# Cross-attention block: the first half of the context requested from two queues, in another order

## The chip, the cores and the metric

The program runs on the 8 cores of one Trainium2 chip, one batch element to each core, with no traffic between the cores. The metric is the device time of the slowest core in microseconds (us), the median of several runs. Each core has five engines that take their instructions in order: PE (TensorE, matrix products), ACT (ScalarE), DVE (VectorE), POOL (GpSimd) and SP (SyncE, which here only asks for transfers). They meet through semaphores. Transfers are asked for by an engine and carried out by the DMA engines that the core has.

## The reference

```python
def layer_norm(x, gamma, beta, eps=1e-05): ...
q = layer_norm(query, gq, betq);  c = layer_norm(context, gkv, betkv)
Q = (q @ Wq + bq) ...;  K = (c @ Wk + bk) ...;  V = (c @ Wv + bv) ...      # 16 heads of 32
attn = softmax(einsum('bhqd,bhkd->bhqk', Q, K) * HEAD_DIM ** -0.5)
out = einsum('bhqk,bhkd->bhqd', attn, V) ... @ Wo + bo
# the block
x = x + tanh(g_xattn[0]) * cross_attention(_layernorm(x), ctx_1024, ...)
x = x + tanh(g_ffn[0]) * ffn(_layernorm(x), W1, b1, W2, b2)   # weights rounded to -1, 0, 1 by their mean size; relu
```

For one core: 224 rows of `x`, 750 rows of context, width 512, hidden width 2048, all float32. The part that matters below is the context's layer norm: each of the 750 context rows needs its own mean and variance before anything else can be done with it.

## The kernel before

The work of each engine is a list of steps written out by hand: `SP_STEPS`, `PE_STEPS`, `ACT_STEPS`, `DVE_STEPS` and `POOL_STEPS` (lines 58 to 112). An engine walks its list in order, and a step that waits holds up all steps behind it on that engine. There is no planner.

**The context** lies in `ctx_raw` (in the trace this is the tile `work`) as 6 tiles of 125 rows by 512. Row `p` of tile `i` is context row `6p + i`. The first half is tiles 0 to 2, the second half tiles 3 to 5. A transfer over 125 rows is avoided: the 112 rows that divide by 16 (`DMA_ROWS`, "most") and the last 13 ("rest") are asked for apart. Six transfers bring the context, in five steps (lines 497 to 505): `ctx.0` is the last 13 rows of tiles 0, 1 and 2 (78 KB); `ctx.1`, `ctx.2`, `ctx.3` are the 112 rows of tile 0, 1, 2 (224 KB each); `ctx.4` is two transfers, the 112 rows and the 13 rows of tiles 3, 4 and 5 (672 and 78 KB). Each step has its own semaphore `ctx_loaded[i]`. `cols.0` (line 507) asks for the column constants, 22 KB. In the kernel before SP asks for all of them, then for `w.0` (first half of Wk), `x.0` and the other weights.

**What the engines do with it.** DVE starts with `pick.0`, then `cols.0` (lines 917 to 921: wait for the constants, four small operations on them), then `bn.0`, `bn.1`, `bn.2` (line 935: statistics of tiles 0, 1, 2), `ag.0` and `refine.0` (lines 941 to 944 and 482 to 488: mean and reciprocal deviation of the first half; POOL takes a power in between, line 1086), and `norm.0` (line 954). Then come `bn.3` to `bn.5`, `ag.1`, `refine.1` for the second half. The waits of `bn` are these:

```python
if i == 0:
    dve.wait_ge(ctx_loaded[0], 16)
dve.wait_ge(*((ctx_loaded[i + 1], 16) if i < TH else (ctx_loaded[TH + 1], 32)))
```

So `bn.0` needs the last 13 rows and tile 0, `bn.1` tile 1, `bn.2` tile 2, and `bn.3` all of the second half. `norm.0` is shared: ACT normalises tile 0 (line 813), POOL tile 1 (line 1092), DVE tile 2 (line 954), and they start when `refine.0` is done. PE then turns the tiles (line 603, `cx.0` to `cx.3`) and ACT lifts the turned tiles out of PSUM (line 829), which begins a long stretch of ACT and DVE work: splitting the turned context and the weights into two half-precision parts each (lines 319, 338, 453, 467), the products for the keys, values and queries (line 556), the scores (line 664) and the softmax (lines 692, 862, 983). PE begins with 70 small products (`warm.0`, line 589) that have no use but to keep it running.

ACT's list begins with `norm.0`. The first ACT instruction of the program is a load of its function table, which carries the line of `norm.0`.

Of the kernel before, what the change touches and what calls it, by code (L numbers as in the profile page):

```python
# [36 lines left out]
KT, KR = 6, 125  # L37
KH = NK // 2
TH = KT // 2
# [8 lines left out]
DMA_ROWS = KR // 16 * 16  # L48
# [7 lines left out]
SHIFT = 24.0  # L56

SP_STEPS = """
    ctx.0 cols.0 ctx.1 ctx.2 ctx.3 ctx.4 w.0 x.0 w.1 w.2 w.3 w.4 ff.0 gates.0 w.5 rows.0 ff.1 ff.2 w.6 ff.3 ff.4 qm.0
    qm.1 qm.2 qm.3 qm.4 qm.5 qm.6 qm.7 qm.8 qm.9 qm.10 qm.11 w.7 ff.5 ff.6 ff.7 km.12 km.13 km.14 km.15 km.16 km.17  # L60
    km.18 km.19 km.20 km.21 km.22 km.23 bo.0 b2.0 store.0 store.1 store.2 store.3
"""

PE_STEPS = """
# [10 lines left out]
"""  # L75

ACT_STEPS = """
    norm.0 cx.0 cx.1 cx.2 cx_hi.1 w_hi.0 cx_hi.0 cx.3 cx_hi.3 w_hi.1 norm.1 cx_hi.2 w_hi.2 cx.4 cx.5 w_hi.3 cx_hi.4
    w_hi.4 cx.6 w_hi.5 cx.7 norm.2 k_hi.0 norm.3 cx_hi.6 w_hi.6 xx.0 k_hi.1 xx.1 k_hi.2 xx.2 tanh.0 xx.3 xx_hi.3
    w_hi.9 k_hi.3 sum.0 q_hi.0 sum.1 q_hi.1 q_hi.2 sum.2 sum.3 q_hi.3 k_hi.4 sum.4 k_hi.5 sum.5 k_hi.6 sum.6 k_hi.7  # L80
    sum.7 mr.0 v.0 expo.0 expo.1 expo.2 expo.3 expo.4 expo.5 round.0 sum.8 round.2 v.1 expo.6 expo.7 round.5 expo.8
    sum.9 mr.1 expo.9 expo.10 expo.11 round.7 round.4 v.2 expo.12 expo.13 round.6 expo.14 sum.10 expo.15 expo.16
    expo.17 o.0 sum.11 expo.18 expo.19 expo.20 expo.21 v.3 round.3 sum.12 mr.2 expo.22 sum.13 expo.23 expo.24 expo.25
    expo.26 expo.27 sum.14 v.4 expo.28 sum.15 expo.29 expo.30 o.1 expo.31 v.5 o.2 expo.32 expo.33 expo.34 expo.35 mr.3
    o.3 expo.36 expo.37 expo.38 expo.39 expo.40 expo.41 expo.42 o.4 expo.43 round.11 o.5 expo.44 expo.45 expo.46
    expo.47 round.14 round.9 round.10 o.6 round.8 o.7 round.12 round.15 yt.0 round.13 f1.0 f1.1 f1.2 yt.1 f1.3 f1.4
    f1.5 f1.6 f1.7
"""

DVE_STEPS = """  # L90
# [57 lines left out]
def gated_block(nc, x, ctx_in, w_q, w_k, w_v, w_o, w1t, w2t, cols, bo, b2, g_x, g_f, out):  # L148
    with ExitStack() as ctx:
        def sb(name, shape, dt):  # L150
            return ctx.enter_context(nc.sbuf_tensor(name, shape, dt))

        def sem(name):
            return ctx.enter_context(nc.semaphore(name))
# [3 lines left out]
        ctx_raw = work[0:KR, 0:2 * KT * D].bitcast(F32).rearrange("p (i d) -> p i d", i=KT)  # L158
# [13 lines left out]
               for k, n in enumerate("kqvo")}  # L172
# [27 lines left out]
        gates = sb("gates", [P, 6], F32)  # L200
# [29 lines left out]
        ctx_loaded = [sem(f"ctx_loaded{h}") for h in range(TH + 2)]  # L230
# [11 lines left out]

        step_done = {(kind, by): sem(f"{kind}_by_{by}") for kind, by in
                     sorted({(kind, by) for (kind, _), (by, _) in TAKEN_BY.items()})}
        bn_done, stats_step, stats_ready, rstd_step, norm_ready = sem("bn_done"), sem("stats_step"), sem("stats_ready"), sem("rstd_step"), sem("norm_ready")
        ctx_normed = [sem(f"ctx_normed_{e}") for e in ("a", "p", "v")]
# [18 lines left out]
        def tile(t):  # L265
            return slice(t * HQ, (t + 1) * HQ)
# [17 lines left out]
        def after(eng, kind, *which):  # L284

            for by in ("act", "dve", "pool"):
                places = [TAKEN_BY[kind, i][1] for i in which if TAKEN_BY[kind, i][0] == by]
                if places:
                    eng.wait_ge(step_done[kind, by], max(places) + 1)
# [125 lines left out]
        def stack_move(eng, kind, i):  # L415

            half_of, j, n = i // (3 * HC), i // 3 % HC, i % 3
            if kind == "qm":
                part, cs, stack, stage, done = (0, 1, 0)[n], slice(0, DC), q_stack, q_stage, q_stacked
                after(eng, "q_lo" if part else "q_hi", *range(DC))  # L420
            else:
                part, cs, stack, stage, done = (0, 0, 1)[n], slice(2 * half_of, 2 * half_of + 2), k_stack, k_stage, k_stacked[half_of]
                after(eng, "k_lo" if part else "k_hi", *range(4 * half_of, 4 * half_of + 4))
            eng.dma_start(stack[HD * n:HD * (n + 1), DC * j + cs.start:DC * j + cs.stop, :],
                          stage[HD * j:HD * (j + 1), part, cs, :]).then_inc(done, 16)
# [63 lines left out]

        REFINE_STEPS = 3  # L490

        block = ctx.enter_context(nc.Block())

        @block.sync
        def _(sp):
            for kind, i in STEPS["sp"]:
                if kind == "ctx":


                    rows = ctx_in.rearrange("(p i) d -> p i d", i=KT)  # L500
                    most, rest, first, second = slice(0, DMA_ROWS), slice(DMA_ROWS, KR), slice(0, TH), slice(TH, KT)
                    parts = {0: ((rest, first),), TH + 1: ((most, second), (rest, second))} \
                        .get(i, ((most, slice(i - 1, i)),))
                    for p, t in parts:
                        sp.dma_start(ctx_raw[p, t, :], rows[p, t, :]).then_inc(ctx_loaded[i], 16)  # L505
                elif kind == "cols":
                    sp.dma_start(col[:, :], cols).then_inc(small_loaded, 16)
                elif kind == "gates":
                    for n, g in enumerate((g_x, g_f)):
                        sp.dma_start(g_raw[0:1, n:n + 1], g.partition_broadcast(1)).then_inc(gates_loaded, 16)  # L510
                elif kind == "x":
                    sp.dma_start(x_res[:, :, :], x.rearrange("(t p) d -> p t d", t=2)).then_inc(x_loaded, 16)
                elif kind == "w":

                    name, c = WEIGHTS[i // 2], slice(i % 2 * 2, i % 2 * 2 + 2)
                    src = {"q": w_q, "k": w_k, "v": w_v, "o": w_o}[name]
                    sp.dma_start(raw[name][:, c, :], src[:, c, :]).then_inc(w_loaded[name][i % 2], 16)
                elif kind == "bo":
                    sp.wait_ge(q_stacked, 16 * 3 * HC)
                    sp.wait_ge(score_ready, 64)  # L520
                    sp.dma_start(bias_row, bo.partition_broadcast(HQ)).then_inc(bo_loaded, 16)
                elif kind == "b2":

                    sp.wait_ge(x_biased, 2)
                    sp.dma_start(bias_row, b2.partition_broadcast(HQ)).then_inc(b2_loaded, 16)
                elif kind == "ff":

                    q = slice(i % 4 * 2 * PIECE, (i % 4 + 1) * 2 * PIECE)
                    if i >= 4:

                        after(sp, "w_lo", *range(DC * (i - 4), DC * (i - 3)))
                    to, frm = (w1_raw, w1t) if i < 4 else (w2_raw, w2t)
                    sp.dma_start(to[:, q], frm[:, q]).then_inc(piece_loaded[i], 16)
                elif kind == "rows":

                    sp.wait_ge(minus_ready, 1)
                    for r in range(HC):
                        sp.dma_start(k_stack_flat[SPLIT_ROWS + r:SPLIT_ROWS + r + 1, :],
                                     minus_m[DC * (HC - 1 - r):DC * (HC - 1 - r) + H, :]).then_inc(rows_set, 16)
                elif kind in ("km", "qm"):  # L540
                    stack_move(sp, kind, i)
                elif kind == "store":

                    w = slice(i % 2 * D // 2, (i % 2 + 1) * D // 2)
                    sp.wait_ge(out_ready, i + 1)
                    sp.dma_start(out[tile(i // 2), w], x_res[:, i // 2, w]).then_inc(out_stored, 16)

            sp.wait_ge(out_stored, 4 * 16)

        @block.tensor  # L550
        def _(pe):
# [27 lines left out]
            for kind, i in STEPS["pe"]:  # L579
# [11 lines left out]
                elif kind == "busy":  # L591

                    bank, _, _, _ = fill(kind, i)
                    for _ in range(FEW_PRODUCTS):
                        pe.matmul(bank[:, 0:P], ident16[:, :], ident16[:, :], start=True, stop=True)
# [200 lines left out]
        def _(act):  # L796
            on = nc.scalar

            def filled(kind, i):
                at = FILL_AT[kind, i]  # L800
                act.wait_ge(fill_ready, FILLED_AT[kind, i] + 1)
                return ps_fill[:, at % 2, :]

            for kind, i in STEPS["act"]:
                if kind == "tanh":
                    bank = filled("gate", i)
                    on.activation(g_tanh, bank[:, 0:2], ACT.Tanh).then_inc(tanh_ready, 1)
                elif kind == "norm":

                    act.wait_ge(norm_ready, min(i, 2) + 1)  # L810
                    if i < 2:
                        t = i * TH
                        on.activation(ctx_raw[:, t, :], ctx_raw[:, t, :], ACT.Identity, bias=rstd[0:KR, 2, t:t + 1],
                                      scale=rstd[0:KR, 3, t:t + 1]).then_inc(ctx_normed[0], 1)
                    else:
                        t = KT + i - 2
# [23 lines left out]
                elif kind == "v":  # L840
                    bank, p, u = filled(kind, i), i // 3, i % 3
# [22 lines left out]
                elif kind == "o":  # L864
# [4 lines left out]
                    c, t = i // 2, i % 2  # L869
# [292 lines left out]
```

## Time and profile before

| | |
|---|---|
| median of 3 runs | 146.4 us (145.97 to 150.54) |
| profiled execution | 147.51 us |
| its span on the slowest core (core 2) | 145.7 us |
| spans of the 8 cores | 142.8 to 145.7 us |
| busy, share of that span | PE 86%, DVE 77%, ACT 67%, POOL 34% |

A span runs from a core's first instruction to its last. Times in the rows are us from the span's start on that core unless marked otherwise. "L935" is line 935 of the kernel. In brackets behind a row stands how long the engine had been idle before it, and what ended that.

### The profile page before, as it was taken

The numbers are of one execution on the slowest core, as the hardware profiler recorded it, in microseconds if no ns is written. First come the engines' busy times: TensorE is split into PE (matmuls) and PEld (weight loads), VectorE is DVE, ScalarE is ACT, GpSimd is POOL, SyncE is SP. The second block draws the span as 40 slices with busy tenths as digits, with TensorE's granted clock in tenths as the row PEclk, the third lists the DMA queues.
The fourth block names the chain that finished last, engine by engine and source line by source line (L and its number), as shares of the span: only waits on it lengthen the run. The fifth ranks groups of instructions, "written<-read, shape, count | busy, mean of one in ns | idle before, by whom it ended". The sixth has DMA issues, their size and how long they took to land.

```text
span 145.7 us, 3369 instructions; the slowest of 8 cores (142.8 to 145.7 us)
## 1 busy us (share of the span) xinstructions
PE 125.7 (86%) x1274; PEld 93.4 (64%) x1274; DVE 112.3 (77%) x260; ACT 97.1 (67%) x192; POOL 49.6 (34%) x69
## 2 busy tenths in 40 slices
PE   4924987879999698999999899997868799999992
PEld 4924964549644276756875566654424599999991
DVE  2338697997989967799989999999958985945411
ACT  3004999878856508999997999898998467650000
POOL 3013522118830007902091547007097567000000
PEclk9998799999999959999999999999999999999999
DMA  4899999999998799100597000200000100001111
GB/s 91 159 248 284 380 279 291 270 407 305 286 221 201 233 277 297 43 0 0 126 305 178 9 0 0 63 4 2 0 0 15 53 7 0 4 0 32 36 32 32
DMA packets 5704, 18.82 MB, mean 129 GB/s; under 512 B 1246, under 2 KB 2142, under 8 KB 4664
## 3 DMA queue, kind: packets, MB, share of 16 engines
q1 hardware_dynamic: 5304, 17.46, 42.2%
q0 software_dynamic: 384, 1.15, 3.3%
q8 instruction: 10, 0.16, 0.4%
q14 instruction: 6, 0.05, 0.1%
HBM read 15.06 MB, written 0.46 MB: 107 GB/s over the span
## 4 chain that ended last, share of the span: by engine, by line
PE 47%; DVE 20%; ACT 12%; issue 7%; DMA 6%; POOL 4%; SPq 2%; DVEq 0%; ACTq 0%; POOLq 0%
PE ps_fill L556 29%; PE ps_fill L777 9%; DMA work<-ctx_in 6%; PE ps_score L664 5%; ACT work L862 4%; DVE row_max L983 3%; DVE wk_parts L372 2%; DVE o_norm L1003 2%; ACT x_normed L880 2%; DVE stats L935 2%; DVE wk_parts L382 2%; PE ps_pv L711 2%; PE ps_exp L692 2%; SPq L505 1%; POOL w_ternary L406 1%
## 5 line engine op out<-in xcount | busy, mean ns | idle before, releaser
L983 DVE TENSOR_REDUCE row_max<-ps_score 112x2 f32<-112x750 f32 x32 | 29.9, 935 | 5.0 <-PE ps_score L664 4.9
L862 ACT ACTIVATE work<-ps_exp 125x448 f32<-125x448 f32 x48 | 23.2, 547 | 2.3 <-PE ps_exp L692 1.0
L556 PE MATMUL ps_fill<-wv_parts,ctx_t 128*125 128x256 f16 x144 | 19.4, 288 | 0.0
L556 PE MATMUL ps_fill<-ctx_t,wk_parts 128*128 128x375 f16 x96 | 17.2, 323 | 1.8 <-DVE wk_parts L467 1.2
L556 PEld LDWEIGHTS ps_fill<-wv_parts,ctx_t 128*125 128x125 f16 x144 | 16.6, 143 | 1.7 <-issue 1.7
L372 POOL TENSOR_TENSOR wk_parts<-work 125x224 f32<-125x224 f32 x16 | 11.5, 740 | 17.8 <-DVE wk_parts L382 17.0
L880 ACT ACTIVATE x_normed<-w_raw 128x1024 f32<-128x1024 f32 x16 | 16.9, 1056 | 0.1
L391 ACT ACTIVATE w_raw<-w_raw,inverse_scale 128x1024 int32<-128x1024 f32 x15 | 16.9, 1156 | 0.0
L692 PE MATMUL ps_exp<-q_stack,k_stack 100*128 100x224 f16 x96 | 14.3, 262 | 0.9 <-ACT work L862 0.7
L556 PE MATMUL ps_fill<-w_raw,work 128*112 128x256 f16 x128 | 14.1, 273 | 0.0
L664 PE MATMUL ps_score<-k_stage,q_stage 32*112 32x375 f16 x64 | 11.9, 368 | 2.5 <-DVE row_max L983 2.3
L556 PEld LDWEIGHTS ps_fill<-w_raw,work 128*112 128x112 f16 x128 | 13.9, 130 | 0.0
L556 PEld LDWEIGHTS ps_fill<-ctx_t,wk_parts 128*128 128x128 f16 x96 | 8.6, 97 | 8.0 <-issue 2.5
L777 PE MATMUL ps_fill<-x_t,w_ternary 128*128 128x112 f16 x256 | 12.9, 213 | 0.7 <-ACT x_t L886 0.7
L777 PEld LDWEIGHTS ps_fill<-x_t,w_ternary 128*128 128x128 f16 x256 | 12.7, 98 | 0.9 <-issue 0.9
L711 PE MATMUL ps_pv<-work,values 125*32 125x224 f32 x192 | 11.6, 358 | 1.0 <-DVE o_norm L1005 0.9
L692 PEld LDWEIGHTS ps_exp<-q_stack,k_stack 100*128 100x128 f16 x96 | 7.7, 106 | 6.3 <-ACT work L862 3.0
L589 PE MATMUL ps_fill<-ident 128*128 128x128 f16 x120 | 9.8, 262 | 2.0 <-POOL ident L1070 2.0
L894 ACT ACTIVATE k_stack<-ps_fill,b_cols 128x112 f32<-128x112 f32 x32 | 8.7, 355 | 4.2 <-PE ps_fill L777 4.2
L372 DVE TENSOR_TENSOR wk_parts<-work 125x224 f32<-125x224 f32 x32 | 11.4, 382 | 0.0
L589 PEld LDWEIGHTS ps_fill<-ident 128*128 128x128 f16 x120 | 9.7, 123 | 2.1 <-POOL ident L1065 2.0
L664 PEld LDWEIGHTS ps_score<-k_stage,q_stage 32*112 32x112 f16 x64 | 4.0, 122 | 10.6 <-DVE row_max L983 7.5
(124 smaller groups left out, 207.5 us busy)
## 6 DMA issues: line engine op xcount, KB each, us to landing
w_raw<-w1t SPq DMA_DIRECT2D x4, 1024.0 KB, 20.3
w_raw<-w2t SPq DMA_DIRECT2D x4, 1024.0 KB, 9.6
k_stack<-k_stage POOLq DMA_DIRECT2D x12, 93.8 KB, 7.8
k_stack<-k_stage SPq DMA_DIRECT2D x12, 93.8 KB, 4.6
w_raw<-w_k SPq DMA_DIRECT2D x2, 512.0 KB, 11.7
w_raw<-w_q SPq DMA_DIRECT2D x2, 512.0 KB, 13.1
w_raw<-w_v SPq DMA_DIRECT2D x2, 512.0 KB, 17.7
w_raw<-w_o SPq DMA_DIRECT2D x2, 512.0 KB, 15.3
```

Of the source, the lines that this page charges most:

```text
L372: on.tensor_tensor(folds[:, i % PROBS, :], probs[:, i % PROBS, 0:NQ], probs[:, i % PROBS, NQ:2 * NQ], ALU.add).then_inc(step_done["fold", ...
L391: done = on.activation(frm.bitcast(I32), frm, ACT.Copy, scale=scale)
L556: done = pe.matmul(out_ap, left(a, c), right(b, c), start=first and n == 0, stop=last and n == total - 1)
L589: pe.matmul(ps_fill[:, 1, 0:P] if i < 2 else ps_exp[:, 2, 0:P], ident16[:, :], ident16[:, :], start=True, stop=True)
L664: pe.matmul(ps_score[0:HQ, b, 0:KH], q_stage[rows, 0, c, tile(t)], k_stage[rows, 0, c, half(s)], start=True, stop=True, tile_position=(HD ...
L692: last = pe.matmul(ps_exp[0:rows, i % 3, t % 2 * NQ:(t % 2 + 1) * NQ], k_stack[0:STACK_ROWS, h, t * KR:t * KR + rows], q_stack[0:STACK_ROW ...
L711: last = pe.matmul(ps_pv[HD * j:HD * (j + 1), 0:NQ], values[:, 2 * u + k, c * P + j * HD:c * P + (j + 1) * HD], probs[:, (HC * i + j) % PR ...
L777: last = pe.matmul(bank[:, j * HQ:(j + 1) * HQ], w1q[:, k, chunk(4 * g + j)], x_t[:, part, k, tile(t)], start=not part and not j and not k ...
L862: on.activation(probs[:, i % PROBS, :], ps_exp[0:KR, i % 3, 0:2 * NQ], ACT.Exp, scale=EXP_SCALE).then_inc(exp_done, 1)
L880: on.activation(x_z_flat[:, :], piece_of(w1_raw if i < 8 else w2_raw, i), ACT.Abs, accum_out=abs_sum[:, i:i + 1]).then_inc(piece_summed, 1)
L894: last = on.activation(f1_lift[:, i % RING, j * HQ:(j + 1) * HQ], bank[:, j * HQ:(j + 1) * HQ], ACT.Relu, bias=b1_col[:, c:c + 1])
L983: on.tensor_reduce(row_max[:, c, t, s, 2 * pair:2 * pair + 2], ps_score[0:HQ, :, 0:KH], AX.X, ALU.max) \
```

## The change

`load_context` takes the code that asks for the context out of SP's loop, word for word, so that ACT can call it too. ACT's list now begins with two steps, `ctx.2` (112 rows of tile 1) and `ctx.0` (the last 13 rows of tiles 0 to 2). SP's list begins `ctx.1 ctx.3 cols.0 ctx.4` in place of `ctx.0 cols.0 ctx.1 ctx.2 ctx.3 ctx.4`. The rest of SP's and ACT's lists keeps its order, and the lists of DVE, PE and POOL, and every wait, are as they were.

```diff
 SP_STEPS = """
-    ctx.0 cols.0 ctx.1 ctx.2 ctx.3 ctx.4 w.0 x.0 w.1 w.2 w.3 w.4 ff.0 gates.0 ...
+    ctx.1 ctx.3 cols.0 ctx.4 w.0 x.0 w.1 w.2 w.3 w.4 ff.0 gates.0 ...
 ACT_STEPS = """
-    norm.0 cx.0 cx.1 cx.2 cx_hi.1 ...
+    ctx.2 ctx.0 norm.0 cx.0 cx.1 cx.2 cx_hi.1 ...
...
+        def load_context(eng, i):
+            rows = ctx_in.rearrange("(p i) d -> p i d", i=KT)
+            most, rest, first, second = slice(0, DMA_ROWS), slice(DMA_ROWS, KR), slice(0, TH), slice(TH, KT)
+            parts = {0: ((rest, first),), TH + 1: ((most, second), (rest, second))}.get(i, ((most, slice(i - 1, i)),))
+            for p, t in parts:
+                eng.dma_start(ctx_raw[p, t, :], rows[p, t, :]).then_inc(ctx_loaded[i], 16)
...
         def _(sp):
                 if kind == "ctx":
-                    ...
+                    load_context(sp, i)
...
             for kind, i in STEPS["act"]:
-                if kind == "tanh":
+                if kind == "ctx":
+                    load_context(act, i)
+                elif kind == "tanh":
```

## Rows read from the trace of the kernel before

**Rows 1.** Cores: us from first to last instruction, mean granted clock.
```profile
core 0: 142.9 us, clock 0.987
core 2: 145.7 us, clock 0.977
core 3: 143.9 us, clock 0.976
```

**Rows 2.** Chain that ended last, core 2, in order: start us, us, what.
```profile
3.51 9.23 DMA work<-ctx_in
12.76 1.89 DVE stats L935 x3
```

**Rows 3.** SP's requests in time order, core 2: start us, us, line, out<-in, count.
```profile
0.73 0.43 SPq L505 DMA_DIRECT2D work<-ctx_in  x1
1.22 0.36 SPq L507 DMA_DIRECT2D col_consts<-cols  x1
1.62 2.29 SPq L505 DMA_DIRECT2D work<-ctx_in  x5
```

**Rows 4.** DVE in time order, core 2, up to the second half's statistics.
```profile
3.37 0.17 DVE L918 TENSOR_SCALAR z_cols<-col_consts 128x16 f32<-128x16 f32 x1 [0.86 <-DMA col_consts<-cols]
...
3.61 0.16 DVE L921 TENSOR_SCALAR qk_cols<-col_consts 128x8 f32<-128x8 f32 x1
5.72 0.69 DVE L935 BATCH_NORM_STATS2 stats<-work 125x6 f32<-125x512 f32 x1 [1.95 <-DMA work<-ctx_in]
6.74 0.69 DVE L935 BATCH_NORM_STATS2 stats<-work 125x6 f32<-125x512 f32 x1 [0.32 <-DMA work<-ctx_in]
8.85 0.69 DVE L935 BATCH_NORM_STATS2 stats<-work 125x6 f32<-125x512 f32 x1 [1.41 <-DMA work<-ctx_in]
9.57 0.31 DVE L941 BATCH_NORM_AGGREGATE mean_var<-stats 125x2 f32<-125x6 f32 x3
...
11.96 0.55 DVE L954 TENSOR_SCALAR work<-work,rstd 125x512 f32<-125x512 f32 x1
12.76 1.88 DVE L935 BATCH_NORM_STATS2 stats<-work 125x6 f32<-125x512 f32 x3 [0.25 <-DMA work<-ctx_in]
```

**Rows 5.** The same on core 0: third tile, aggregate, norm, second half.
```profile
7.98 0.69 DVE L935 BATCH_NORM_STATS2 stats<-work 125x6 f32<-125x512 f32 x1 [0.49 <-DMA work<-ctx_in]
8.71 0.31 DVE L941 BATCH_NORM_AGGREGATE mean_var<-stats 125x2 f32<-125x6 f32 x3
...
11.09 0.55 DVE L954 TENSOR_SCALAR work<-work,rstd 125x512 f32<-125x512 f32 x1
11.55 1.87 DVE L935 BATCH_NORM_STATS2 stats<-work 125x6 f32<-125x512 f32 x3
```

**Rows 6.** ACT in time order, core 2.
```profile
0.72 1.28 ACT L813 ACT_TABLE_LOAD   x1 [0.72 <-PEq L1155]
11.96 0.81 ACT L813 ACTIVATE work<-work,rstd 125x512 f32<-125x512 f32 x1 [9.95 <-DVE rstd L488]
13.67 1.92 ACT L829 ACTIVATE values<-ps_exp,z_cols 128x375 f32<-128x375 f32 x3 [0.90 <-PE ps_exp L603]
```

**Rows 7.** Stretches, core 2: engines' busy us (count), clock, DMA share, GB/s.
```profile
2.00:4.00 2.00, 1.96 (x19) 1.99 (x20) 0.91 (x5) 0.01 (x1) 0.00 (x0) 1.00 0.93 161
4.00:6.00 2.00, 2.00 (x22) 2.00 (x20) 0.28 (x1) 0.00 (x0) 0.00 (x0) 1.00 0.64 107
6.00:8.00 2.00, 2.00 (x34) 2.00 (x32) 1.11 (x2) 0.00 (x0) 0.00 (x0) 1.00 0.98 237
8.00:10.00 2.00, 0.22 (x4) 0.05 (x1) 1.09 (x5) 0.00 (x0) 0.00 (x0) 1.00 1.06 282
14.00:16.00 2.00, 2.00 (x15) 1.94 (x14) 1.12 (x6) 2.00 (x5) 0.73 (x1) 0.50 0.97 315
18.00:20.00 2.00, 1.66 (x25) 1.49 (x22) 2.00 (x5) 2.00 (x5) 0.44 (x2) 1.00 1.05 305
20.00:25.00 5.00, 3.84 (x28) 2.42 (x27) 4.26 (x15) 4.97 (x10) 1.88 (x2) 1.00 1.01 277
```

More of the change, by code:

```diff
@@ L58 @@
 SP_STEPS = """
-    ctx.0 cols.0 ctx.1 ctx.2 ctx.3 ctx.4 w.0 x.0 w.1 w.2 w.3 w.4 ff.0 gates.0 w.5 rows.0 ff.1 ff.2 w.6 ff.3 ff.4 qm.0
-    qm.1 qm.2 qm.3 qm.4 qm.5 qm.6 qm.7 qm.8 qm.9 qm.10 qm.11 w.7 ff.5 ff.6 ff.7 km.12 km.13 km.14 km.15 km.16 km.17
-    km.18 km.19 km.20 km.21 km.22 km.23 bo.0 b2.0 store.0 store.1 store.2 store.3
+    ctx.1 ctx.3 cols.0 ctx.4 w.0 x.0 w.1 w.2 w.3 w.4 ff.0 gates.0 w.5 rows.0 ff.1 ff.2 w.6 ff.3 ff.4 qm.0 qm.1 qm.2
+    qm.3 qm.4 qm.5 qm.6 qm.7 qm.8 qm.9 qm.10 qm.11 w.7 ff.5 ff.6 ff.7 km.12 km.13 km.14 km.15 km.16 km.17 km.18 km.19
+    km.20 km.21 km.22 km.23 bo.0 b2.0 store.0 store.1 store.2 store.3
 """
@@ L77 @@
 ACT_STEPS = """
[L78 to L87, printed above, removed]
+    ctx.2 ctx.0 norm.0 cx.0 cx.1 cx.2 cx_hi.1 w_hi.0 cx_hi.0 cx.3 cx_hi.3 w_hi.1 norm.1 cx_hi.2 w_hi.2 cx.4 cx.5
+    w_hi.3 cx_hi.4 w_hi.4 cx.6 w_hi.5 cx.7 norm.2 k_hi.0 norm.3 cx_hi.6 w_hi.6 xx.0 k_hi.1 xx.1 k_hi.2 xx.2 tanh.0
+    xx.3 xx_hi.3 w_hi.9 k_hi.3 sum.0 q_hi.0 sum.1 q_hi.1 q_hi.2 sum.2 sum.3 q_hi.3 k_hi.4 sum.4 k_hi.5 sum.5 k_hi.6
+    sum.6 k_hi.7 sum.7 mr.0 v.0 expo.0 expo.1 expo.2 expo.3 expo.4 expo.5 round.0 sum.8 round.2 v.1 expo.6 expo.7
+    round.5 expo.8 sum.9 mr.1 expo.9 expo.10 expo.11 round.7 round.4 v.2 expo.12 expo.13 round.6 expo.14 sum.10
+    expo.15 expo.16 expo.17 o.0 sum.11 expo.18 expo.19 expo.20 expo.21 v.3 round.3 sum.12 mr.2 expo.22 sum.13 expo.23
+    expo.24 expo.25 expo.26 expo.27 sum.14 v.4 expo.28 sum.15 expo.29 expo.30 o.1 expo.31 v.5 o.2 expo.32 expo.33
+    expo.34 expo.35 mr.3 o.3 expo.36 expo.37 expo.38 expo.39 expo.40 expo.41 expo.42 o.4 expo.43 round.11 o.5 expo.44
+    expo.45 expo.46 expo.47 round.14 round.9 round.10 o.6 round.8 o.7 round.12 round.15 yt.0 round.13 f1.0 f1.1 f1.2
+    yt.1 f1.3 f1.4 f1.5 f1.6 f1.7
 """
@@ L497, in _ @@
                 if kind == "ctx":
[L500 to L505, printed above, removed]
+                    load_context(sp, i)
                 elif kind == "cols":
```

## The prediction

> **What bounds the kernel now.** I read the spans of the cores first, then the chain of waits, then the timelines of DVE, SP and ACT in the opening, and last the stretches. The spans say that core 2 sets the time, so its start and its end are what counts [rows 1]. The chain of waits, followed back from the end, opens with a transfer: 9.23 us from the last request for the second half of the context at 3.51 us to its landing, and then DVE's statistics of that half at 12.76 us [rows 2]. Before that nothing useful happens on any engine but DVE, so the opening is a chain of transfer, statistics, norm. But the transfer is only just the last one in: DVE waited 0.25 us for it on core 2, having ended `norm.0` at 11.96 + 0.55 = 12.51 us [rows 4], and on core 0 it waited for nothing there, the statistics of the second half follow `norm.0` directly [rows 5]. So two things end at nearly the same time: the second half's landing, and the first half's chain on DVE, which is landing of the third tile at 8.85 us, its statistics, aggregate at 9.57, reciprocal deviation, norm at 11.96 [rows 4]. Whatever moves the aggregate moves the opening one for one, in either direction.
>
> What follows cannot swallow a shift. ACT waits 9.95 us for the first norm, 0.90 us for the first turned tiles [rows 6], and is then busy for 2.00 of 2.00 us and 4.97 of 5.00 us; DVE is busy 2.00 of 2.00 us from 18 to 20 us and 4.26 of the 5.00 us after [rows 7]. Both lists run back to back on work that hangs on `norm.0` and on the second half. I carry a shift of the opening to the end undiminished.
>
> **The change, part by part.** *Requests.* SP takes 0.43 us for the first one and starts the next after 0.49; five more take 2.29 us, 0.47 each [rows 3]. The first large transfer is now asked for at 0.73 instead of 1.62 us: 0.89 us earlier. `ctx.3` moves from 2.56 to about 1.2 us, the constants from 1.22 to about 1.7 us, and everything behind `ctx.4` comes two requests (0.97 us) sooner. ACT's two requests cost it about 0.9 us at the start, and its table load comes that much later; both are hidden by the 9.95 us that ACT waits [rows 6]. If that wait were gone they would cost 0.9 us.
>
> *When ACT asks.* No row shows a request by ACT. At best it asks at 0.72 us, when it begins; at worst behind its table load, at 0.72 + 1.28 = 2.00 us and 2.47 us [rows 6]. I take the first: the two steps stand ahead of `norm.0`, and the load carries `norm.0`'s line.
>
> *When the first half has landed.* Before, DVE found tile 0 at 5.72, tile 1 at 6.74 and tile 2 at 8.85 us [rows 4], with the last 13 rows and the constants ahead of them. At the same pace from a start 0.89 us earlier the third tile is there at 7.96 us. The 78 KB of the last rows, which used to travel ahead of the large transfers, now travel among them: at the 237 and 282 GB/s of 6 to 10 us [rows 7] that is 0.3 us. So 8.26 us on core 2, and 7.98 - 0.59 = 7.39 us on core 0 [rows 5]. Bounds: no earlier than 6.1 us, if two queues did away with the slow opening (worked out under the first rival); no later than 8.85 us, if nothing is won. Between them I stay near the row of the same transfers, 8.26 us.
>
> A rule and a row pull apart here. From 4 to 6 us the DMA engines were busy for only 0.64 of the time and moved 107 GB/s, against 282 GB/s later [rows 7], so there is room that a second queue might fill. The Trainium skill says (DMA: Bandwidth & Descriptors, "Issuing engines are not separate DMA queues") that transfers asked for by different engines run on the same DMA engines and interleave. By it the landing stays at 8.26 us; by the unused share it goes towards 6.1 us.
>
> *What is late next: the constants.* This is the step that decides the sign. The constants were asked for second and were there at 3.37 us [rows 3, 4]; DVE had worked them in by 3.61 + 0.16 = 3.77 us and then stood idle for 1.95 us before the first tile. Now they stand in SP's queue behind `ctx.1` and `ctx.3`, 448 KB. Transfers asked for by SP landed in the order in which they were asked for: constants, tile 0, tile 1, tile 2, second half [rows 2 to 4]. So the constants land no earlier than about tile 2, at 8.26 us. DVE's list is unchanged: `cols.0` stands ahead of `bn.0`. Behind that wait are queued all three statistics of the first half, which used to be done, but for the last, before tile 2 came. From the landing on DVE now needs the four small operations, 3.77 - 3.37 = 0.40 us, and three statistics back to back, 1.88 us (the row of three [rows 4]): with 0.03 us of gaps 2.31 us to the aggregate, where before it took 9.57 - 8.85 = 0.72 us. The last 13 rows, which `bn.0` also needs, are second of only two in ACT's queue and land before that; they do not count further.
>
> *The sum.* Core 2: aggregate at 8.26 + 2.31 = 10.57 instead of 9.57 us, +1.00. `norm.0` on ACT, POOL and DVE starts 1.00 us later; POOL's power and DVE's refinement in between are unchanged. DVE ends its norm at 13.51 us and goes on with the second half there, not at 12.76: +0.75, since the 0.25 us wait is gone. The second half, asked for 0.97 us sooner, is there by 12.74 even if it gains nothing. Core 0: 7.39 + 2.31 = 9.70 instead of 8.71 us, +0.99, and no wait there to absorb any of it. ACT's list carries +1.00, DVE's +0.75; I take +0.9. PE now idles from 8.2 to about 13.8 us instead of 12.8; its clock was at the lower level (0.50) from 14 to 16 us already [rows 7], and I cost that at nothing, the bound being under the third rival.
>
> The sum is made against the profiled execution, 147.51 us (span 145.7 us); it gives 148.4 us. That execution is 1.1 us above the median of the runs shown, 146.4 us, and I carry the difference over: **147.3 us**. With the landing uncertain by 0.6 us either way and the cold clock, this case runs from 146.7 to 148.2 us.
>
> **Rivals.** *First, faster: two queues cure the slow opening.* Place: the transfers between 2 and 6 us, which moved 161 and 107 GB/s [rows 7]. If the 772 KB of first half and constants went at 237 GB/s throughout, they would take 3.26 us; the constants took 3.37 - 1.22 = 2.15 us from request to landing, so landing is at 0.73 + 2.15 + 3.26 = 6.1 us. Then the aggregate comes at 8.45 us, 1.1 us earlier on core 2 but only 0.26 us on core 0, where it was at 8.71. The slowest core gains between 0.3 and 1.35 us: about 145.7 us. It decides where landing falls under 7.5 us on core 2 (8.26 - 0.75) and 6.4 us on core 0 (7.39 - 0.99). For it: the 0.64 share. Against it: that share was low while several requests already stood in one queue, so the queue was not short of requests. Chance 0.2.
>
> *Second: the constants do not wait for the large transfers.* Then DVE has its first two statistics done as before and only the 0.59 us of the landing is left: aggregate at 8.26 + 0.72 = 8.98 us, `norm.0` done at 11.92 on core 2, second half there at about 12.1; 0.6 us won, 145.8 us. Against it speaks the order of landings. Chance 0.1.
>
> *Third, slower still: ACT asks late.* The change would then not do what it says: tile 1 and the last rows are asked for at 2.00 and 2.47 us, later than tile 1 was at worst before (2.09) by their order in the queue, and land with or after tile 2 at up to 8.85 us. With 2.31 us behind that, the aggregate is at 11.16, +1.6 us; 148.0 us. Add the longer cold clock: core 3, at a mean of 0.976 against 0.987, took 1.0 us longer than core 0 [rows 1], an upper bound for it; 149.0 us. Chance 0.15.
>
> **How the numbers follow.** The forecast has 0.55. Faster cases hold 0.3 together and center on 145.7 to 145.8; the third reaches 148.0 to 149.0. The range 145.6 to 148.4 leaves out about half of the first rival's spread and a part of the third's, together under 0.2. Over or under 2% (2.9 us, about what a measurement of this kernel can tell from no change) would be below 143.5 or above 149.3 us: the first needs more than the 1.35 us that the best landing gives, 0.02; the second needs the third rival with all its parts and more, 0.04. Within 2%: 0.94.
>
> **What would show it.** In DVE's timeline after, right: the operations on the constants wait for their transfer until 7 us or later, three statistics follow without a gap, the aggregate comes at about 10 us, and no wait for the second half stands ahead of `bn.3`. Wrong: the constants there before 5 us (second rival), or all landed before 6.4 us (first). ACT's two requests at 0.7 us, or behind the table load (third). ACT and DVE showing new idle time between 18 and 30 us would say that the shift is swallowed there.

## The result and the profile after

The changed kernel takes 147.61 us (median of 22 runs) against 147.02 us for the kernel before (22 runs). The ratio is 1.0075, 95% interval 1.0046 to 1.0105: slower by 0.7 to 1.5 us, and within 2%. The ratio compares only executions in the faster of two states of the chip, and so differs from the ratio of the two medians. The forecast was 147.3 us and +0.9 us; it was made from a median of 146.4 us for the kernel before, 0.6 us lower than the one above, so the difference is the number to hold against the result.

The spans of three cores (core, us, mean granted clock), to be held against [rows 1]:

```profile
core 2: 143.9 us, clock 0.988
core 5: 146.5 us, clock 0.965
core 6: 143.6 us, clock 0.988
```

Another core is now the slowest, and core 2 by itself is shorter than it was. A single core's span holds more than this change. From 52 to 54 us the clock was at the lower of its two levels (0.50) on core 2 before and on core 5 after, and at the upper level on core 2 after (in this order; columns as in [rows 7]):

```profile
52.00:54.00 2.00, 2.00 (x10) 1.44 (x8) 0.83 (x3) 0.00 (x0) 0.00 (x0) 0.50 0.94 277
52.00:54.00 2.00, 2.00 (x11) 2.00 (x10) 1.66 (x4) 0.00 (x0) 0.00 (x0) 0.50 0.99 207
52.00:54.00 2.00, 2.00 (x18) 1.49 (x16) 2.00 (x4) 0.91 (x1) 0.94 (x1) 1.00 0.88 221
```

So I read the mechanism from the timeline of one core, and sizes from means of the eight cores.

The chain of waits of the kernel after (core 5; start, length, what), where [rows 2] had the second half of the context:

```profile
1.63 6.50 DMA col_consts<-cols
...
8.55 1.79 DVE stats L938 x3
```

The transfer at the head of the chain is no longer the context at all. It is the 22 KB of constants, 6.50 us from their request to landing, and then all three statistics of the first half. What SP asks for, and then ACT's instructions, in time order, core 5 (against [rows 3] and [rows 6]):

```profile
0.73 0.86 SPq L498 DMA_DIRECT2D work<-ctx_in  x2
1.63 0.43 SPq L508 DMA_DIRECT2D col_consts<-cols  x1
2.10 0.96 SPq L498 DMA_DIRECT2D work<-ctx_in  x2
```

```profile
0.73 1.12 ACTq L498 DMA_DIRECT2D work<-ctx_in  x2
1.88 1.28 ACT L816 ACT_TABLE_LOAD   x1 [1.88 <-issue]
12.75 0.81 ACT L816 ACTIVATE work<-work,rstd 125x512 f32<-125x512 f32 x1 [9.58 <-DVE rstd L488]
```

Both queues start at 0.73 us; ACT's table load has gone behind its two requests, where it costs nothing, since ACT still waits 9.58 us for the first norm. DVE in time order on core 5, against [rows 4, 5]:

```profile
8.15 0.17 DVE L921 TENSOR_SCALAR z_cols<-col_consts 128x16 f32<-128x16 f32 x1 [5.64 <-DMA col_consts<-cols]
...
8.39 0.17 DVE L924 TENSOR_SCALAR qk_cols<-col_consts 128x8 f32<-128x8 f32 x1
8.46 1.87 DVE L938 BATCH_NORM_STATS2 stats<-work 125x6 f32<-125x512 f32 x3
10.37 0.31 DVE L944 BATCH_NORM_AGGREGATE mean_var<-stats 125x2 f32<-125x6 f32 x3
...
12.75 0.55 DVE L957 TENSOR_SCALAR work<-work,rstd 125x512 f32<-125x512 f32 x1
13.21 1.87 DVE L938 BATCH_NORM_STATS2 stats<-work 125x6 f32<-125x512 f32 x3
```

DVE stands idle for 5.64 us until the constants are there, then does three statistics one directly behind the other (1.87 us, as long as the three of the second half), and the second half's statistics follow the norm with no wait in brackets. The aggregate stands 10.37 - 8.15 = 2.22 us behind the constants.

The same stretches as in [rows 7] (length, PE, PEld, DVE, ACT, POOL busy with counts, clock, DMA share, GB/s):

```profile
2.00:4.00 2.00, 1.96 (x19) 1.99 (x20) 0.51 (x1) 1.17 (x1) 0.00 (x0) 1.00 0.88 283
4.00:6.00 2.00, 2.00 (x22) 2.00 (x20) 0.00 (x0) 0.00 (x0) 0.00 (x0) 1.00 0.99 139
14.00:16.00 2.00, 2.00 (x11) 2.00 (x11) 1.57 (x6) 1.38 (x3) 0.28 (x1) 0.50 1.00 311
20.00:25.00 5.00, 3.83 (x27) 2.72 (x28) 4.26 (x14) 5.00 (x11) 1.93 (x2) 1.00 1.01 253
```

From 2 to 4 us the DMA engines now move 283 GB/s, where core 2 had 161 [rows 7]; the means of the eight cores are 262 and 123 GB/s. So this part of the slow opening is gone. But e3 below, which has one queue and differs from the kernel before only in the place of the constants, already has 221 GB/s there. From 4 to 6 us DVE does nothing, where it did 0.28 us. The DMA engines are busy for 0.99 and yet move only 139 GB/s (means: 161 GB/s, 151 before). And from 20 to 25 us ACT and DVE are as full as before, so the shift went through.

The table gives means over the eight cores of each profiled execution, worked out from their traces, in us from the span's start. A landing is the last count on the semaphore of that transfer; the aggregates are the starts of the first operation of `ag.0` and `ag.1` on DVE. The last column is the mean span less the second aggregate.

| kernel | last 13 rows | tile 0 | tile 1 | tile 2 | constants | 1st aggregate | second half | 2nd aggregate | mean span | rest |
|---|---|---|---|---|---|---|---|---|---|---|
| before | 3.19 | 5.52 | 6.84 | 8.25 | 3.39 | 9.00 | 11.70 | 13.86 | 143.79 | 129.93 |
| after | 6.11 | 4.96 | 5.25 | 6.89 | **7.56** | 9.80 | 11.26 | 14.55 | 145.10 | 130.55 |
| e1 constants first | 5.34 | 5.86 | 4.81 | 7.61 | 4.15 | 8.37 | 10.85 | 13.15 | 143.09 | 129.94 |
| e2 constants used later | 6.24 | 4.83 | 5.23 | 6.92 | 7.31 | 8.19 | 10.92 | 13.15 | 143.16 | 130.01 |
| e3 one queue, constants late | 3.19 | 4.28 | 5.12 | 7.44 | **8.02** | 10.25 | 11.40 | 15.00 | 144.95 | 129.95 |
| e4 one queue, used later | 3.20 | 4.27 | 5.10 | 7.18 | 7.88 | 7.93 | 11.41 | 13.37 | 143.38 | 130.01 |
| e5 last rows first | 4.15 | 4.57 | 6.92 | 5.79 | 7.37 | 8.27 | 10.83 | 13.10 | 143.46 | 130.36 |
| e6 constants by ACT | 4.09 | 4.51 | 7.15 | 6.33 | **11.19** | 13.42 | 10.79 | 18.17 | 148.18 | 130.01 |
| e7 by ACT, used later | 4.06 | 4.41 | 7.31 | 6.52 | **11.27** | 8.66 | 10.79 | 14.75 | 144.79 | 130.04 |
| e9 rows alone by ACT | 4.04 | 4.49 | 5.24 | 6.58 | 6.88 | 7.34 | 10.80 | 12.76 | 142.67 | 129.91 |
| e10 small ones by ACT | 4.92 | 4.19 | 5.39 | 7.77 | 4.47 | 8.52 | 10.98 | 13.28 | 143.18 | 129.90 |

Two things are to be seen. Tiles 0 to 2 all land earlier after the change, tile 2 by 1.36 us, and the last 13 rows, though later than before, still ahead of tile 2; and the aggregate still comes 0.80 us later. And the last column hardly moves (129.90 to 130.55) while the second aggregate runs from 12.76 to 18.17 us: what comes after it takes as long whatever the opening did.

### The profile page after: what moved, and what is told of

Same layout as the page of the kernel before. It is cut to its first block, busy times and chain, and to the rows that moved or that the text cites. A ratio compares the mean times of both kernels' runs of the same rounds, so it can differ in the third digit from the quotient of the medians.

```text
span 146.5 us, 3369 instructions; the slowest of 8 cores (143.6 to 146.5 us)
## 1 busy us (share of the span) xinstructions
PE 126.2 (86%) x1274; PEld 93.9 (64%) x1274; DVE 112.1 (77%) x260; ACT 97.1 (66%) x192; POOL 49.6 (34%) x69
## 4 chain that ended last, share of the span: by engine, by line
PE 47%; DVE 22%; ACT 13%; issue 7%; DMA 4%; POOL 4%; SPq 1%; DVEq 0%; ACTq 0%; POOLq 0%
PE ps_fill L557 28%; PE ps_fill L778 9%; DMA col_consts<-cols 4%; PE ps_score L665 4%; DVE row_max L986 4%; DVE o_norm L1006 3%; ACT work L865 3%; DVE wk_parts L372 2%; ACT values L832 2%; DVE stats L938 2%; DVE wk_parts L382 2%; PE ps_pv L712 2%; ACT x_normed L883 1%; POOL w_ternary L406 1%; PE ps_exp L693 1%
```

## The experiments

Theory A was that all of the loss is DVE's step on the constants, waiting in order behind the large transfers. Theory B was that the loss comes from the second queue or from the colder clock. Four kernels were made to tell them apart. "Before" and "after" name the two kernels.

**e1, constants first.** From after:

```diff
-    ctx.1 ctx.3 cols.0 ctx.4 w.0 ...
+    cols.0 ctx.1 ctx.3 ctx.4 w.0 ...
```

> The changed kernel with one step moved: SP asks for the constants first, then ctx.1, ctx.3, ctx.4; ACT still asks for ctx.2 and ctx.0. Theory A (what the change lost, it lost because DVE's step on the constants waits behind the large transfers): the constants are there by about 3 us, the statistics run as the tiles land, the aggregate comes at about 8.0 us against 9.0 us (mean of the cores) in the kernel before, and the ratio to the kernel before is 0.992 to 0.998. Theory B (the loss comes from elsewhere: the second queue delays the second half and the weights, or the colder clock): still 1.004 to 1.010.

Measured: ratio to before 0.996 (0.9919 to 1.0002), constants at 4.15 us, first aggregate at 8.37. Moving one small request in SP's list takes the loss away. The constants came 1.1 us later than the 3 us expected. Tile 2 pays for the move: 7.61 against 6.89 us.

**e2, constants used later.** From after, no request moved:

```diff
 DVE_STEPS
-    pick.0 cols.0 bn.0 bn.1 bn.2 ag.0 refine.0 ...
+    pick.0 bn.0 bn.1 bn.2 ag.0 cols.0 refine.0 ...
```

> The changed kernel with DVE's step on the constants moved behind the first aggregate, where DVE otherwise waits about 1.1 us for POOL's power; all requests as in the changed kernel. Theory A: the aggregate comes 0.7 us after the last tile of the first half, at about 7.7 us, the second half's landing at about 11.3 us becomes the gate of the second statistics, ratio to the kernel before 0.991 to 0.997. Theory B: 1.004 to 1.010, since no request has moved.

Measured: 0.9944 (0.9905 to 0.9983). The requests and the two queues are those of after, and the landings lie within 0.35 us of it; only the order on DVE differs, and the kernel is faster than both. DVE on its slowest core (core 5):

```profile
6.41 1.88 DVE L938 BATCH_NORM_STATS2 stats<-work 125x6 f32<-125x512 f32 x3 [3.90 <-DMA work<-ctx_in]
8.33 0.31 DVE L944 BATCH_NORM_AGGREGATE mean_var<-stats 125x2 f32<-125x6 f32 x3
...
8.75 0.17 DVE L921 TENSOR_SCALAR z_cols<-col_consts 128x16 f32<-128x16 f32 x1
...
11.17 1.87 DVE L938 BATCH_NORM_STATS2 stats<-work 125x6 f32<-125x512 f32 x3
```

The constants are worked in without a wait, in the gap that POOL's power leaves. The aggregate came at 8.19 us (mean), not the 7.7 I had expected: the three statistics still run back to back, now behind the last 13 rows (6.24 us), which stand second in ACT's queue.

**e3, one queue, constants late.** From before; ACT asks for nothing:

```diff
-    ctx.0 cols.0 ctx.1 ctx.2 ctx.3 ctx.4 w.0 ...
+    ctx.0 ctx.1 ctx.2 ctx.3 cols.0 ctx.4 w.0 ...
```

> The kernel before with one step moved: SP asks for the constants behind ctx.3 instead of second; ACT asks for nothing. Theory A: the constants land with tile 2 at 8 to 9 us, three statistics follow back to back, the aggregate comes about 1.6 us later than in the kernel before, ratio 1.008 to 1.014. Theory B: no loss without the second queue, 0.998 to 1.002.

Measured: 1.0072 (1.0034 to 1.0110). The loss of the whole change, out of one small request moved, with no second queue. DVE on its slowest core (core 2):

```profile
7.64 0.17 DVE L918 TENSOR_SCALAR z_cols<-col_consts 128x16 f32<-128x16 f32 x1 [5.14 <-DMA col_consts<-cols]
...
9.85 0.32 DVE L941 BATCH_NORM_AGGREGATE mean_var<-stats 125x2 f32<-125x6 f32 x3
...
12.70 1.87 DVE L935 BATCH_NORM_STATS2 stats<-work 125x6 f32<-125x512 f32 x3
```

I had expected the aggregate 1.6 us later than before and a ratio of at least 1.008; it was 1.25 us. Tile 2 itself came 0.81 us sooner with the constants out of its way.

**e4, one queue, constants used later.** From e3, with DVE's order of e2.

> The kernel before with the constants asked for behind ctx.3 and DVE's step on them moved behind the first aggregate: one queue, nothing that waits for the constants early. If the second queue is what brings the first half in earlier: tile 2 lands at 7.5 to 8.5 us on this one queue, only the earlier request (0.4 us) is won, ratio 0.996 to 1.001. If it is only the small transfer out of the way: tile 2 lands at about 7.0 us as in the changed kernel, ratio 0.990 to 0.996.

Measured: 0.9988 (0.9952 to 1.0024), no difference that shows, as by the first reading. Tile 2 lands at 7.18 us, below the 7.5 to 8.5 expected if the second queue did the work, and above the 7.0 of the other reading. So of the 1.36 us that tile 2 gained in after, 8.25 - 7.18 = 1.07 came without any second queue, and 0.3 us at most is left for it. Here the first aggregate (7.93 us) is earlier than in e2, yet the mean span is 0.2 us longer: the statistics of the second half wait for its landing, 11.41 against 10.92 us.

A sentence of the Trainium skill bears on this: transfers started by several engines share the same DMA engines, and starting them from more than one saves only the time it takes to start them (DMA: Bandwidth & Descriptors, "Issuing engines are not separate DMA queues"). The 0.3 us agrees with it, two requests on SP being 0.9 us, and so does the second half, which lands 0.5 us sooner in e2 than here (10.92 and 11.41 us).

After these four, theory A had won, and its second part became: the end follows the aggregate of the second half. Three more kernels tried where the small transfers belong.

**e5, last rows first.** From e2, ACT's list begins `ctx.0 ctx.2` in place of `ctx.2 ctx.0`.

> The changed kernel with DVE's step on the constants behind the first aggregate, and ACT asking for the last 13 rows (ctx.0) ahead of tile 1 (ctx.2). Theory A (since the runs before this one: the end follows the aggregate of the second half, mean span = second aggregate + 129.9 us, and the first half counts only while it holds that one up): the first aggregate comes at about 7.7 us, 0.5 us sooner than with the last rows behind tile 1, but the statistics of the second half wait for its landing at about 11 us, so the ratio stays at 0.993 to 0.997. Theory B (the first half's norm sets the end through ACT's list): 0.989 to 0.992.

Measured: 0.9917 (0.9875 to 0.9959), an interval that touches the ranges of both theories and so does not decide between them; the second aggregate, 13.10 us, is that of e2 (13.15). The expected aggregate was missed: 8.27 us, not 7.7. The last rows did land sooner (4.15 us), but tile 1, behind them in ACT's queue, now came last, at 6.92 us, though SP's tile 2 was through at 5.79.

**e6, constants by ACT.** From after; ACT's list begins `ctx.0 ctx.2 cols.0`, SP's `ctx.1 ctx.3 ctx.4`; DVE's list as before.

```diff
+                elif kind == "cols":
+                    act.dma_start(col[:, :], cols).then_inc(small_loaded, 16)
```

> The changed kernel with the constants asked for by ACT, third behind ctx.0 and ctx.2, and not by SP; DVE's list as in the kernel before, its step on the constants first. Theory A (it is what stands ahead of the constants in their own queue that decides): behind 302 KB in place of 448 KB they land at about 6 us in place of 7.6, the first aggregate at about 8.3 us, the second half a little sooner by one request less on SP, ratio 0.992 to 0.998. Theory B (small transfers land late in company of large ones, whatever the queue): constants at 7 to 8 us, ratio 1.003 to 1.008.

Measured: 1.0306 (1.0262 to 1.0350), over 4 us slower: the largest miss of the study. I had thought that what lies ahead in its own queue decides. With 302 KB ahead in place of 448 KB, the constants landed at 11.19 us in place of 7.56. DVE on core 2:

```profile
10.04 0.17 DVE L923 TENSOR_SCALAR z_cols<-col_consts 128x16 f32<-128x16 f32 x1 [7.53 <-DMA col_consts<-cols]
...
12.25 0.31 DVE L946 BATCH_NORM_AGGREGATE mean_var<-stats 125x2 f32<-125x6 f32 x3
```

**e7, the same requests, used later on DVE.**

> The same requests as in the run with the constants by ACT, and DVE's step on the constants behind the first aggregate. Theory A: first aggregate at about 7.7 us, second half landed at about 10.6 us since SP asks for it 0.45 us sooner, second aggregate at about 12.7 us, ratio 0.990 to 0.995. If the second half does not land sooner for being asked for sooner: as the run with the last rows first, 0.993 to 0.997.

Measured: 1.0118 (1.0082 to 1.0154); both readings missed. The constants land at 11.27 us again, and DVE waits for them even behind the first aggregate. The second half was asked for 0.47 us sooner than in e5 and landed at 10.79 against 10.83 us: no gain from that.

**e8, the second half in smaller packets.** What holds the constants up? The queues' rows of after and of e7 (queue, packets, MB, share) show that the constants are many small packets: 144 more of them for 0.02 MB, 128 of 176 bytes and 16 that only count.

```profile
q10 hardware_dynamic: 154, 0.31, 0.7%
```

```profile
q10 hardware_dynamic: 298, 0.33, 0.8%
```

If the two queues take turns packet by packet, each small packet waits for one packet of SP's queue, which at that time holds the second half in packets of 6 KB. e8 is e7 with that transfer cut into one request per tile, so packets of 2 KB:

```diff
-    ... TH + 1: ((most, second), (rest, second))
+    ... TH + 1: tuple((most, slice(t, t + 1)) for t in range(TH, KT)) + ((rest, second),)
```

> As the run with the constants by ACT and used later, but SP asks for the 112 rows of the second half in three transfers of one tile each, so that one packet is 2 KB in place of 6 KB; two more requests on SP. Theory A (the two queues take turns packet by packet, so the eight small packets of the constants on each DMA engine each wait for one packet of SP's queue): the constants land at 7.5 to 9 us in place of 11.3, tile 1 lands sooner too, second aggregate at about 13.3 us in place of 14.7, ratio 0.994 to 1.002. Theory B (the small transfer waits until the rest of the context is through, whatever the size of its packets): constants at 11 us, ratio 1.008 to 1.014.

Measured: 0.9889 (0.9749 to 1.0029), a wide interval. In its profiled execution core 1 took 148.3 us at a mean clock of 0.965, so I take only landings from it: the constants at 8.87 us (mean), in place of 11.27. Core 3 of e7, then core 3 of e8, the step on the constants:

```profile
10.18 0.17 DVE L923 TENSOR_SCALAR z_cols<-col_consts 128x16 f32<-128x16 f32 x1 [1.38 <-DMA col_consts<-cols]
```

```profile
8.70 0.17 DVE L923 TENSOR_SCALAR z_cols<-col_consts 128x16 f32<-128x16 f32 x1 [0.36 <-DMA col_consts<-cols]
```

The constants land 2.4 us sooner when the other queue brings the same bytes in smaller packets. (SP's requests behind the context come 0.94 us later in e8; what that adds was not tried alone.) So they do not wait until the context is through: the second half lands at 11.09 us. How the two queues share a DMA engine is not shown by this. Counted over the eight cores, 70% of the 176-byte packets of after, where they stand in SP's queue, have another starting 11 or 12 ns later: they go in runs. In e7 it is 16%, in e10 below, beside packets of 2 KB, 29%: most of them start apart, as turns of one packet would have it. But in e8 it is 71%: there they wait once and then go in runs, which is not a shorter turn for each of eight packets. The Trainium skill says that each DMA engine goes round the queues that have work and drains a whole packet, typically 9 to 17 descriptors, before it switches (DMA: Bandwidth & Descriptors, "Queues, rings and completion order"). If one row of the constants is one descriptor, the eight rows of a DMA engine (128 rows over 16 engines) would go in one such turn; e8 agrees with that and e7 does not. Why the two differ stays open. That e5's tile 1, whose 2 KB packets run beside SP's 6 KB ones at the end, is late for the same reason fits but was not tried.

**e9, the last rows alone by ACT.** From after; ACT's list begins `ctx.0`, SP's `ctx.1 ctx.2 ctx.3 cols.0 ctx.4`; DVE's order of e2.

> ACT asks for the last 13 rows alone (ctx.0), SP for ctx.1, ctx.2, ctx.3, the constants and ctx.4; DVE's step on the constants behind the first aggregate. One packet per DMA engine in ACT's queue, so there is hardly a turn to wait for. Theory A: tile 2 lands at about 6.7 us as the last of the first half, first aggregate at 7.4 us, second aggregate at about 13.0 us, set by the second half's landing, ratio 0.989 to 0.996. Theory B (large transfers must be shared by two queues to land early): tile 2 at 7.2 us or later, as on one queue, ratio 0.996 to 1.001.

Measured: 0.9866 (0.9763 to 0.9968). DVE on its slowest core (core 7):

```profile
4.55 2.04 DVE L938 BATCH_NORM_STATS2 stats<-work 125x6 f32<-125x512 f32 x3 [2.04 <-DMA work<-ctx_in]
6.63 0.31 DVE L944 BATCH_NORM_AGGREGATE mean_var<-stats 125x2 f32<-125x6 f32 x3
7.06 0.17 DVE L921 TENSOR_SCALAR z_cols<-col_consts 128x16 f32<-128x16 f32 x1
...
11.03 1.88 DVE L938 BATCH_NORM_STATS2 stats<-work 125x6 f32<-125x512 f32 x3 [1.47 <-DMA work<-ctx_in]
```

The statistics begin at 4.55 us and keep up with the landings; the first half is out of the way, and DVE waits 1.47 us for the second. On five of the eight cores it waits there (0.20 to 1.47 us), on three the norm still ends last.

**e10, both small transfers by ACT.** ACT's list begins `cols.0 ctx.0`, SP's `ctx.1 ctx.2 ctx.3 ctx.4`; DVE's list as before.

> ACT asks for the constants and then the last 13 rows, SP for ctx.1, ctx.2, ctx.3, ctx.4; DVE's list as in the kernel before, its step on the constants first. Theory A (turns packet by packet): the eight small packets take turns with 2 KB packets of ctx.1 and ctx.2 and are there by 4 to 5 us, tile 2 at about 6.9 us, first aggregate at 7.6 us, second aggregate at 12.9 us, ratio 0.988 to 0.996. Theory B: the constants come with or after tile 2, first aggregate at 9 us or later, ratio 1.000 to 1.010.

Measured: 0.9866 (0.9781 to 0.9952). The constants, beside packets of 2 KB, are there at 4.47 us, within the 4 to 5 us expected; tile 2 comes at 7.77 us, later than the 6.9 I had expected, and with it the aggregate (8.52 us, 7.6 expected).

**e11 and e12: e9 and after once more, on one chip.**

> The kernel in which ACT asks for the last 13 rows alone and DVE's step on the constants stands behind the first aggregate, timed once more, for a narrower interval. Theory A (mean span = second aggregate + 130.0 us; second aggregate at 12.8 us against 13.9 before and 14.6 in the changed kernel): 1.1 us under the kernel before, ratio 0.990 to 0.995.

> The changed kernel once more, on the same chip as the run beside it. Theory A: second aggregate about 0.7 us later than in the kernel before, ratio 1.004 to 1.010, and so 1.0 to 1.8% over the run beside it.

Measured: 0.9915 (0.9859 to 0.9970) and 1.0040 (1.0000 to 1.0080). The second aggregate is at 12.92 and 14.52 us, against 12.76 and 14.55 the first time. e9 beats both kernels.

## Why the prediction was right, and where not

*The mechanism.* The constants end the wait and three statistics follow without a gap: shown by the profile after, by e3 (the loss without a second queue) and by e2 (a gain with both queues, when only DVE's order is mended). The second rival, that the constants do not wait, falls by their landing at 7.56 us in the mean. The first rival, that two queues cure the slow opening, falls as a cause: the second queue is worth 0.3 us (e4), and the rate from 2 to 4 us came back with one queue, too (e3). From 4 to 6 us the share rose from 0.71 to 1.02 and the rate only from 151 to 161 GB/s (means), so the low share that spoke for it was no room to fill. Yet tile 2 landed under the marks that the prediction had set for this rival: 6.61 us on core 2 (mark 7.5) and 6.20 us on core 0 (mark 6.4). An early landing of the tiles was not the cure, since the constants came behind them, at 7.11 and 6.93 us. The third rival falls by ACT's first request at 0.73 us.

*The landing: mis-sized.* Tile 2 was to come 0.59 us sooner; the mean gained 1.36 us (8.25 to 6.89). I had reckoned with bytes and with the earlier start. The constants are few bytes, but moving them from in front of the large transfers was worth 0.81 us by itself (e3: 8.25 to 7.44), of which SP's earlier request (2.05 in place of 2.56 us) explains 0.5 us at most. What I had left out is that the slow stretch from 2 to 4 us hung on the place of the constants in the one queue (e3: 221 GB/s, 123 before).

*The constants: mis-sized the other way.* I had them land with tile 2. They landed 0.67 us behind it (7.56 against 6.89). The time from there to the aggregate was right: 2.31 us forecast, 2.22 measured.

*The sum.* These two errors pull against each other, and so, by luck, the aggregate came out near: +1.0 us forecast, +0.80 in the means. Core by core it moved by -0.22 to +1.93 us. On core 2, on which the sum was made, the errors did not balance and the sum has the wrong sign: constants used at 7.14 us, where 8.26 was forecast, the aggregate at 9.35 us, where 10.57 was forecast and 9.57 had been, and the second statistics earlier than before, too:

```profile
7.14 0.17 DVE L921 TENSOR_SCALAR z_cols<-col_consts 128x16 f32<-128x16 f32 x1 [4.63 <-DMA col_consts<-cols]
...
9.35 0.32 DVE L944 BATCH_NORM_AGGREGATE mean_var<-stats 125x2 f32<-125x6 f32 x3
...
12.20 1.87 DVE L938 BATCH_NORM_STATS2 stats<-work 125x6 f32<-125x512 f32 x3
```

Core 2's 8.85 us for tile 2 [rows 4] was the latest of the eight cores' in that execution, the other seven having it between 7.94 and 8.52 us; the sum for core 0 [rows 5] stood nearer to the typical one. And core 2 was the slowest core before for a second reason as well, its stretch at the lower clock from 52 to 54 us.

*From the opening to the end.* A later aggregate was carried undiminished, as forecast: the mean span less the second aggregate stays within 0.65 us over eleven kernels, while the aggregate moves by 5.4 us. The second aggregate came 0.69 us later (13.86 to 14.55), the forecast having +0.75 to +1.0 for the work in front of it; the ratio says 1.1 us (0.7 to 1.5), and 0.6 us (0 to 1.2) when timed again in e12. The surplus of the profiled execution is at least in part the clock. After the change, four of its cores (0, 3, 5 and 7) fall to the lower level a second time between 50 and 62 us, and they take 131.2 to 131.3 us from the second aggregate to the end, the other four 129.8 to 129.9. Before, two cores do so (2 and 7: 131.0 and 130.9 us, the others 129.4 to 130.0), in e12 one (131.1 us). Whether a later opening makes this more frequent is not settled. For an earlier aggregate the premise "one for one, in either direction" did not hold: in e4 the first aggregate came 1.07 us sooner than before and the second 0.49 us, in e9 1.67 and 1.10 us, since DVE then waits for the second half.

## What to carry to other kernels

Before moving a transfer back in a queue, look up what the engine that waits for it has behind that wait: here 22 KB that were first needed when the turned tiles were lifted (13.67 us in the kernel before [rows 6]) held up 1.9 us of statistics, because their consumer's step stood first in an in-order list. Mend the consumer's place first (it costs nothing), then the order of the requests. And look at the packets before using a second queue: in these runs it paid for the last 13 rows, one packet for each row (e9), and lost most for the constants, 128 small packets beside packets of 6 KB (e6, e7).

## What the runs showed of the hardware

A transfer of many small packets can land later behind 302 KB in a second queue than behind 448 KB in the busy one: 11.2 us (e6) against 7.6 (after), while the busy queue brought packets of 6 KB. With 2 KB packets beside it the same transfer took until 8.9 us (e8), and at the very start until 4.5 us (e10). In e7 16% of its packets have another starting 11 or 12 ns later, in e8 71%; what decides between the two is open. With the 22 KB ahead of the large transfers in one queue, the DMA engines moved 123 GB/s from 2 to 4 us, with the 22 KB behind them 221 (before and e3, means). In two queues, the 22 KB in front delayed the last tile by 0.7 us (e1 against after, 7.61 and 6.89 us), of which its later request can explain 0.45 us. A request by ACT took 0.33 to 0.66 us, and the automatic table load went behind ACT's requests (1.88 us in after, 0.72 before). A second stretch at the lower clock, between 50 and 62 us, goes with about 1.4 us more on the core that has it (after: 131.2 to 131.3 against 129.8 to 129.9 us).
